# A graph network's first segment sums with factors and marks in PSUM, and three long column walks written out without the ring

## Chip, cores and metric

One Trainium2 chip, one core, one launch. The metric is the device time in microseconds of one execution. The program works on 25,000 edges (padded to E = 25,088 slots, 128 partitions x T = 196 columns) and 100,000 nodes (padded to NR) with rows of D = 32 numbers in f32.

## The reference, cut to what matters

```
x = layernorm(x + appnp(x, src, dst))        # 10 steps over the same graph
x = layernorm(x + attention(x, w, src, dst)) # softmax over the edges of each dst
x = layernorm(x + tensor_product(x, weight, rel, src, dst))
x = layernorm(x + two_gcn_layers(x, src, dst))

def appnp(feat, src, dst):
    deg  = segment_sum(1, dst)
    norm = where(deg > 0, deg ** -0.5, 0)
    for _ in range(10):
        h = h * norm
        h = segment_sum(h[src], dst) * norm
        h = 0.9 * h + 0.1 * feat
```

The edges are sorted by dst. Only nodes that are a dst of some edge have incoming sums; all other nodes pass through layers that need nothing but their own row.

## The kernel before, in words

SBUF holds one edge slot per partition and column: partition p has the slots T*p to T*p + 195. Rows for the slots lie in tiles of 196 x 32 numbers per partition (xd: the row of the slot's dst; xs: of its src; bufA, bufB, bufN; bufG, with room for 196 x RW numbers, RW = 34).

Rows are fetched by indirect DMAs on POOL (GpSimd), one for each column: 128 rows, one per partition, by an index column. One queue issues them one after the other, so a walk over 196 columns is 196 instructions. There are two forms. **Written out**: `own_rows` (line 646), `fetch` (659) and `put` (664) unroll their loop over columns and address the tiles directly. **Through the ring**: `gather` (on SP from line 491, on POOL line 617 to 627) and `scatter` (629 to 639) are loops over groups of U = 14 columns. SP copies 14 index columns into `ring_idx[h]` (line 494), POOL waits for them and issues 14 gathers into `ring_rows[h]` (line 624), SP waits until all have landed and copies them to their place in bufG (line 499). Two halves h alternate. The scatter does it the other way round: SP stages indices and rows (lines 601, 602), POOL issues 14 writes to `out` (line 636). Three walks take this form in this run: the node records into bufG, the second layer's source rows, and the final writes.

Order of the work:

1. Degrees are counted with PE; SP and ScalarE write `node_records` (row, slot, degree) to HBM. POOL meanwhile fetches 90 columns of xd.
2. "Dense rounds" on PE, DVE and ScalarE compute all nodes that need no neighbours. Beside them POOL gathers the records of all src nodes into bufG: `gather(0, rec, RW)`, then 24 columns of xd (`own_rows(IDLE[0])`).
3. DVE clears xs (line 1363) for zeros which ScalarE's queue writes to HBM, waits for the records, picks candidates (`greatest`), waits for the zeros to be stored, copies the rows out of the records to xs (line 1604), makes the factors (1606 to 1613), multiplies into bufN, transposed to (d j) (line 1619), copies bufN to bufA (1620) and runs `segment_sums`: a scan over 32 x 196 with marks `contf` (line 1382, bf16), a product on PE that hands on the carry from partition to partition, and 32 instructions that add it (`add_carries`, line 1370). Then it makes the bytes of the candidates' ids in `x_bytes` (bf16), compares them with `x_iota` and multiplies (1652, 1654, 1657).
4. POOL meanwhile fetches 64 columns of `cand_feeders`, 4 more of xd, then, each behind a result of DVE, the edge records, rows and slots of the short list. DVE decides a path; in this run the short one. Seven small steps follow on PE and DVE, then the tenth sum over all edges and the first layer norm, in PARTS = 5 parts of 42 columns (28 in the last).
5. Attention (`layer_rows(0)`: 46 + 46 indirect DMAs), the tensor product (the ring's second walk beside DVE's loop over 14 groups, from line 2015), two GCN layers (`layer_rows(1)`, `(2)`), a layer norm in five parts, and the scatter of 196 columns to `out`.

The order is written by hand; semaphores alone hold it. In step 3, DVE runs in order: a wait ahead of line 1604 holds all that is behind it. ScalarE, behind the square roots of the factors, has nothing until the first layer norm. POOL issues in order too.

## Time and profile before

| | |
|---|---|
| median of 3 runs | 2254.58 us (2254.18 to 2255.11) |
| the profiled execution | 2252.2 us |
| its span | 2250.4 us |
| busy: DVE, POOL, PE, ScalarE | 1350.4, 1334.5, 810.1, 346.4 us |
| chain that ended last | POOL 44%, DVE 21%, issue 19%, DMA 7%, PE 6% |

A timeline row gives the start from the span's start, the busy time, the engine, the line, the operation, the tiles (written <- read) and, in brackets, how long the engine sat idle before it and what ended that. A row with "x32" is 32 instructions in a row.

### The profile page before, as it was taken

How to read it: one execution, taken by the hardware profiler on the slowest of the kernel's cores; microseconds unless marked ns; L12 is line 12 of the kernel's file. 1: busy time of each engine (PE TensorE's matmuls, PEld its weight loads, DVE VectorE, ACT ScalarE, POOL GpSimd, SP SyncE). 2: the span in 40 equal slices, each digit the busy share in tenths (PEclk: the TensorE clock that was granted, in tenths of full speed). 3: DMA queues.
4: the chain of work that ended last, by engine and by line, in shares of the span. 5: the costliest groups of instructions: out<-in, count | busy, mean ns of one | idle time of the engine just before them, and what ended most of it. 6: DMA issues, size and time to landing. Idle time of an engine off the chain costs nothing.

```text
span 2250.4 us, 11815 instructions
## 1 busy us (share of the span) xinstructions
PE 810.1 (36%) x2563; PEld 412.5 (18%) x2563; DVE 1350.4 (60%) x1897; ACT 346.4 (15%) x456; POOL 1334.5 (59%) x1261
## 2 busy tenths in 40 slices
PE   9718999701000450000007777772000683000000
PEld 2204555301000210000003333330000562000000
DVE  9927888686120329992988999999931931290000
ACT  0045565400000000210011010100300352010000
POOL 7846777788777778474027777100374047357776
PEclk9958999955555575555555555555555797555555
DMA  3193444431000020101022212000101010100100
GB/s 104 38 392 128 130 133 130 118 129 58 2 8 8 12 69 8 64 13 65 0 69 50 46 44 44 27 16 0 63 13 66 25 40 13 64 20 26 29 26 15
DMA packets 74627, 129.57 MB, mean 58 GB/s; under 512 B 32541, under 2 KB 57758, under 8 KB 72166
## 3 DMA queue, kind: packets, MB, share of 16 engines
q1 hardware_dynamic: 24214, 69.63, 8.1%
q0 software_dynamic: 40064, 18.67, 6.0%
q10 hardware_dynamic: 10320, 40.98, 5.0%
q14 instruction: 23, 0.19, 0.0%
q8 instruction: 6, 0.10, 0.0%
HBM read 61.47 MB, written 57.58 MB: 53 GB/s over the span
## 4 chain that ended last, share of the span: by engine, by line
POOL 44%; DVE 21%; issue 19%; DMA 7%; PE 6%; ACT 1%; DVEq 1%; SPq 0%; POOLq 0%; ACTq 0%; PEldq 0%
POOL ring_rows L624 9%; POOL out L636 7%; POOL xd L646 6%; POOL bufG L659 6%; POOL landing L664 6%; PE ps L743 4%; POOL cand_feeders L659 4%; DVE bufB L2067 3%; DMA xs<-in_x 2%; DVE bufN L2079 2%; POOL messages L664 1%; DVE bufB L1382 1%; PE ps L940 1%; POOL short_slots L664 1%; DVE bufA L1370 1%
## 5 line engine op out<-in xcount | busy, mean ns | idle before, releaser
L659 POOL DMA_INDIRECT bufG<-edge_table,x_src_i x138 | 132.7, 962 | 359.9 <-DMA edge_table<-xd 217.3
L907 PE MATMUL ps<-w2c_sb,bufN 65*128 65x384 f32 x392 | 266.3, 864 | 151.2 <-DVEq L2078 80.3
L646 POOL DMA_INDIRECT xd<-in_x,dst_i x196 | 262.9, 1341 | 62.0 <-issue 59.1
L624 POOL DMA_INDIRECT ring_rows<-edge_table,ring_idx x196 | 191.3, 976 | 175.8 <-DMA ring_idx<-src_slot_i 115.6
L636 POOL DMA_INDIRECT out<-ring_rows,ring_idx x196 | 195.6, 998 | 105.2 <-issue 58.1
L624 POOL DMA_INDIRECT ring_rows<-node_records,ring_idx x196 | 197.6, 1008 | 99.5 <-issue 61.1
L907 PEld LDWEIGHTS ps<-w2c_sb,bufN 65*128 65x128 f32 x392 | 124.7, 331 | 291.7 <-issue 180.4
L664 POOL DMA_INDIRECT landing<-bufG,x_own_i x138 | 133.8, 969 | 42.0 <-issue 42.0
L1477 DVE TENSOR_TENSOR xs<-xs,bufG 128x1344 f32<-128x1344 f32 (+1 forms) x15 | 22.0, 1465 | 191.9 <-DMA bufG<-landing 190.6
L824 PE MATMUL ps<-bufB,link_f 128*128 128x32 f32 x10 | 3.2, 412 | 358.9 <-DVEq L1549 264.5
L2079 DVE TENSOR_REDUCE bufN<-bufB 128x64 f32<-128x1024 f32 x98 | 117.1, 1206 | 0.0
L1070 ACT ACTIVATE bufA<-xd 128x1344 f32<-128x1344 f32 (+1 forms) x15 | 18.6, 1246 | 594.2 <-DVE xd L1411 538.3
L659 POOL DMA_INDIRECT cand_feeders<-feeders,cand_slot_i x64 | 91.1, 1424 | 19.5 <-issue 19.5
L743 PE MATMUL ps<-xs 128*128 128x512 bf16 x392 | 91.8, 390 | 5.5 <-DVE xs L1207 5.5
L1115 ACT ACTIVATE bufN<-bufN,b_sb,w_sb 64x896 f32<-64x896 f32 x28 | 31.7, 1133 | 316.8 <-PEq L911 295.9
L891 PE MATMUL ps<-diag,ones 128*128 128x128 f32 x2 | 0.8, 500 | 212.4 <-DVE diag L1917 212.4
L2067 DVE TENSOR_TENSOR bufB<-ps,bufN 128x256 f32<-128x256 f32 x196 | 72.7, 411 | 0.0
L824 PEld LDWEIGHTS ps<-bufB,link_f 128*128 128x128 f32 x10 | 2.5, 312 | 360.5 <-DVEq L1549 264.8
L1206 DVE TENSOR_SCALAR xs<-count_up,ta 128x512 bf16<-128x512 int16 x196 | 67.3, 343 | 1.1 <-PE ps L743 1.0
L2062 DVE TENSOR_TENSOR bufB<-ps,bufN 128x512 f32<-128x512 f32 x98 | 66.6, 680 | 1.7
L790 PE MATMUL ps<-bufN,gw_sb 128*128 128x512 f32 x104 | 52.5, 629 | 25.3 <-ACT bufN L1003 13.8
L1207 DVE TENSOR_SCALAR xs<-count_up,tb 128x256 bf16<-128x256 int16 x196 | 54.9, 280 | 0.0
(454 smaller groups left out, 2182.0 us busy)
## 6 DMA issues: line engine op xcount, KB each, us to landing
bufB<-in_x ACTq DMA_DIRECT2D x27, 512.0 KB, 3.5
out<-bufB ACTq DMA_DIRECT2D x25, 512.0 KB, 2.7
edge_table<-xd SPq DMA_DIRECT2D x12, 672.0 KB, 3.0
bufG<-landing SPq DMA_DIRECT2D x12, 672.0 KB, 5.9
node_records<-bufA SPq DMA_DIRECT2D x4, 1700.0 KB, 9.7
node_records<-bufG SPq DMA_DIRECT2D x4, 1700.0 KB, 9.8
bufN<-in_wt_cols ACTq DMA_DIRECT2D x30, 224.0 KB, 3.4
bufG<-in_x SPq DMA_DIRECT2D x4, 1600.0 KB
```

What stands on the lines that cost most here:

```text
L624: pool.indirect_dma_start(ring_rows[:, h, c * width:(c + 1) * width], None, table, bass.IndirectOffsetOnAxis(ap=ring_idx[:, h, c:c + 1], a ...
L636: pool.indirect_dma_start(table, bass.IndirectOffsetOnAxis(ap=ring_idx[:, h, c:c + 1], axis=0), ring_rows[:, h, c * width:(c + 1) * width] ...
L646: pool.indirect_dma_start(xd[:, c, :], None, x[0:NR, :], bass.IndirectOffsetOnAxis(ap=dst_i[:, c:c + 1], axis=0)).then_inc(xd_landed if c ...
L659: pool.indirect_dma_start(dest(c), None, table, bass.IndirectOffsetOnAxis(ap=idx[:, c:c + 1], axis=0)).then_inc(landed, 16)
L664: pool.indirect_dma_start(table, bass.IndirectOffsetOnAxis(ap=idx[:, c:c + 1], axis=0), rows(c), None).then_inc(done, 16)
L743: ins = mm(ps[:, a, 0:LOW], hot_high[k][:, a * P:(a + 1) * P], hot_low[k], start=start, stop=stop)
L907: mm(ps[:, k % 6, 0:R_DIM], hid[s][:, c * P:(c + 1) * P], w2c_sb[:], start=True, stop=True).then_inc(r_ready, 1)
L1206: V.tensor_scalar(hot_low[k], count_up[:], ta[:, col], None, ALU.is_equal).then_inc(hot_ready, 1)
L1207: V.tensor_scalar(hot_high[k], count_up[:, 0:2 * P], tb[:, col], None, ALU.is_equal).then_inc(hot_ready, 1)
L2062: note(V.tensor_tensor(prods[q % 3][:, :, 0:4 * MM].rearrange("p c (k f) -> p c k f", k=2 * MULT), rr[:, :, 0:4 * MM].rearrange("p c (k f) ...
L2067: multiplied[q] = note(V.tensor_tensor(prods[q % 3][:, :, (4 + 2 * o) * MM:(6 + 2 * o) * MM].rearrange("p c (u f) -> p c u f", u=MULT), rr ...
L2079: summed[q] = note(V.tensor_reduce(sums[:, 2 * q:2 * q + 2].rearrange("p c m u -> p c (m u)"), prods[q % 3].rearrange("p c (k f) -> p c k ...
```

## The change

- New names: `lots` cuts the 32 d's of a (d j) tile into lots of 7 (the last of 4); `marks_ps[g]` are three PSUM banks for the marks of lot g (banks 0 to 2 and 3 to 5 in turn); `by_ps` and `infirst_ps` lie in bank 6; `x_bytes` moves to bank 0 as f32.
- ScalarE: behind the dense rounds it copies the marks of lots 0 and 1 to PSUM; behind the factors it waits for the zeros to be stored, copies the rows from the records to xs, then copies each lot of bufA to bufN and brings the marks of the lots to come.
- DVE: the multiply reads the records in bufG and `by_ps` and writes bufA; the scan runs lot by lot with marks from PSUM; the adds read `infirst_ps`. It waits for the copy of the rows only before it overwrites bufG, no longer for the zeros.
- POOL: the record walk, the second layer's walk and the final writes are written out, and address bufG, `src_i`, `src_slot_i`, `node_i` and xd directly. Their waits are on `rec_out`, `table_stored` and `state_ready`, which SP waited on before. SP's part of them is gone.

```diff
+        LOT = 7
+        lots = [slice(d * T, min(d + LOT, D) * T) for d in range(0, D, LOT)]
+        marks_ps = [ps[:, 3 * (g % 2):3 * (g % 2) + 3, :].rearrange("p a b -> p (a b)")[:, 0:lot.stop - lot.start]
+                    for g, lot in enumerate(lots)]
+        by_ps, infirst_ps = ps[:, 6, 0:T], ps[:, 6, 256:256 + T]
+        x_bytes = ps[:, 0, 0:6 * K1].rearrange("p (f k) -> p f k", k=K1)
...
-        x_bytes = sb("x_bytes", [P, 6, K1], BF16)
...
@@ sync
-            for i in range(2):
-                sp.wait_ge(rec_out[i], 16 * 4)
-
-            gather(0, src_i, bufG, RW)
...
-                if k == 1:
-                    gather(H, src_slot_i, bufG, D)
-                else:
+                if k != 1:
                     layer_rows(k // 2)
...
-            dense_stored(sp)
-            for g in range(GROUPS):
-                h = g % 2
-                if g >= 2:
-                    sp.wait_ge(scattered[h], 16 * U * (g // 2))
-
-                sp.wait_ge(state_ready, (g * U) // part(0).stop + 1)
-                sp.dma_start(ring_idx[:, h, :], node_i[:, g * U:(g + 1) * U]).then_inc(out_staged[h], 16)
-                sp.dma_start(ring_rows[:, h, 0:U * D], xd_flat[:, g * U * D:(g + 1) * U * D]).then_inc(out_staged[h], 16)
...
@@ gpsimd
-            gather(0, rec, RW)
+            pool.wait_ge(loaded, 16 * LOADS)
+            for i in range(2):
+                pool.wait_ge(rec_out[i], 16 * 4)
+            for c in range(T):
+                pool.indirect_dma_start(bufG[:, c * RW:(c + 1) * RW], None, rec,
+                                        bass.IndirectOffsetOnAxis(ap=src_i[:, c:c + 1], axis=0)).then_inc(
+                                            records_landed, 16)
...
-            gather(H, tables[2], D)
+            pool.wait_ge(table_stored, 16 * (1 + 2 * PARTS))
+            for c in range(T):
+                if c % U == 0 and c >= 2 * U:
+                    pool.wait_ge(landed[c // U % 2], 16 * U * (c // U // 2))
+                pool.indirect_dma_start(bufG[:, c * D:(c + 1) * D], None, tables[2],
+                                        bass.IndirectOffsetOnAxis(ap=src_slot_i[:, c:c + 1], axis=0)).then_inc(
+                                            landed[c // U % 2], 16)
...
-            scatter(0, out, D)
+            dense_stored(pool)
+            for c in range(PARTS):
+                pool.wait_ge(state_ready, c + 1)
+                for j in range(part(c).start, part(c).stop):
+                    pool.indirect_dma_start(out, bass.IndirectOffsetOnAxis(ap=node_i[:, j:j + 1], axis=0),
+                                            xd[:, j, :], None).then_inc(scattered, 16)
...
@@ scalar
+            act_e.wait_ge(d_done, ROUNDS)
+
+            def bring_marks(g):
+                if g >= 2:
+                    act_e.wait_ge(marks_used, g - 1)
+                A(marks_ps[g], flat2(contf[:])[:, lots[g]], ACT.Copy).then_inc(marks_ready, 1)
+
+            for g in range(2):
+                bring_marks(g)
             act_e.wait_ge(zeros_ready, 1)
...
+            act_e.wait_ge(zeroed, 48)
+            A(xs[:], G_rec[:, :, 0:D], ACT.Copy).then_inc(rows_kept, 1)
+            act_e.wait_ge(scaled_made, 1)
+            for g, lot in enumerate(lots):
+                A(bufN[:, lot], bufA[:, lot], ACT.Copy).then_inc(scaled_kept, 1)
+                if 1 <= g < len(lots) - 1:
+                    bring_marks(g + 1)
             layer_norm(flat(xd[:]), bufA[:])
...
@@ vector
-            def add_carries(last_step):
+            def add_carries(last_step, marks=infirst[:]):
 
                 for d in range(D):
-                    step = V.scalar_tensor_tensor(out=A_jd[:, :, d], in0=infirst[:], scalar=carry[:, d:d + 1],
+                    step = V.scalar_tensor_tensor(out=A_jd[:, :, d], in0=marks, scalar=carry[:, d:d + 1],
                                                   in1=B_dj[:, d, :], op0=ALU.mult, op1=ALU.add)
...
-            gathered(0)
+            dve.wait_ge(records_landed, 16 * T)
...
-            dve.wait_ge(zeroed, 48)
-            link(V.tensor_copy(xs[:], G_rec[:, :, 0:D]))
             dve.wait_ge(act_out, 1)
-            link(V.tensor_tensor(tb[:], scale_s[:], act[:], ALU.mult))
-            link(V.tensor_tensor(scale_s[:], tb[:], tb[:], ALU.mult))
+            link(V.tensor_tensor(by_ps, scale_s[:], act[:], ALU.mult))
+            link(V.tensor_copy(infirst_ps, infirst[:]))
+            link(V.tensor_tensor(scale_s[:], scale_s[:], by_ps, ALU.mult))
             link(V.tensor_scalar(scale_s[:], scale_s[:], 0.9, None, ALU.mult))
...
             dense_stored(dve)
-            link(V.tensor_tensor(N_dj, turned(xs[:]), bd(tb[:]), ALU.mult))
-            link(V.tensor_copy(bufA[:], bufN[:]))
-            n_carry[0] = 3
-            segment_sums()
+            link(V.tensor_tensor(A_dj, G_rec[:, :, 0:D].rearrange("p j d -> p d j"), bd(by_ps), ALU.mult))
+            dve.sem_inc(scaled_made, 1)
+            for g, lot in enumerate(lots):
+                dve.wait_ge(marks_ready, g + 1)
+                V.tensor_tensor_scan(bufB[:, lot], marks_ps[g], bufA[:, lot], 0.0, ALU.mult, ALU.add).then_inc(
+                    marks_used, 1)
+            dve.wait_ge(marks_used, len(lots))
+            dve.sem_inc(tail_ready, 1)
+            n_carry[0] = 4
+            dve.wait_ge(carry_ready, 4)
+            dve.wait_ge(scaled_kept, len(lots))
+            add_carries(link, infirst_ps)
             dve.sem_inc(table_ready, 1)
+            dve.wait_ge(rows_kept, 1)
...
-                    dve.wait_ge(copied[h], 16 * (GROUPS // 2 + 1) + 16 * i)
+                    dve.wait_ge(landed[h], 16 * U * i + 16 * U)
```

## Rows read from the trace of the kernel before

**Rows 1.** Timeline of POOL: start us, us, engine, line, what, [idle before <-releaser].
```profile
446.04 3.87 POOL L646 DMA_INDIRECT xd<-in_x,dst_i  x1 [0.31 <-issue]
...
467.83 0.94 POOL L646 DMA_INDIRECT xd<-in_x,dst_i  x1 [0.30 <-DMA feeders<-lnv]
469.08 3.75 POOL L646 DMA_INDIRECT xd<-in_x,dst_i  x1 [0.31 <-issue]
...
475.66 13.54 POOL L646 DMA_INDIRECT xd<-in_x,dst_i  x1 [0.30 <-issue]
489.51 13.59 POOL L659 DMA_INDIRECT cand_feeders<-feeders,cand_slot_i  x1 [0.30 <-issue]
...
522.84 8.29 POOL L659 DMA_INDIRECT cand_feeders<-feeders,cand_slot_i  x1 [0.30 <-issue]
531.43 2.95 POOL L659 DMA_INDIRECT cand_feeders<-feeders,cand_slot_i  x1 [0.30 <-issue]
...
598.91 0.94 POOL L659 DMA_INDIRECT cand_feeders<-feeders,cand_slot_i  x1 [0.30 <-issue]
```

**Rows 2.** Timeline of DVE in the same stretch, same columns.
```profile
468.57 3.45 DVE L1604 COPY xs<-bufG 128x6272 f32<-128x6272 f32 x1 [4.79 <-DMA short_slots<-xs]
...
474.85 10.78 DVE L1619 TENSOR_TENSOR bufN<-xs,tb 128x6272 f32<-128x6272 f32 x1 [0.22 <-DVE per_edge L1613]
...
489.12 13.22 DVE L1382 TENSOR_TENSOR_SCAN bufB<-contf,bufA 128x6272 f32<-128x6272 bf16 x1
...
503.07 12.41 DVE L1370 SCALAR_TENSOR_TENSOR bufA<-infirst,ps,bufB 128x196 f32<-128x196 f32 x32 [0.73 <-PE ps L824]
...
533.61 13.00 DVE L1657 TENSOR_TENSOR bufB<-bufG,x_bytes 128x2944 bf16<-128x2944 bf16 x4
```

**Rows 3.** Timelines of DVE and POOL: DVE instructions with a PSUM input, gathers beside them.
```profile
97.43 1.22 DVE L1216 TENSOR_TENSOR_SCAN xs<-ones,ps 128x512 f32<-128x512 f32 x1 [0.79 <-PEq L754]
...
97.76 0.94 POOL L646 DMA_INDIRECT xd<-in_x,dst_i  x1 [0.30 <-issue]
...
1987.50 2.41 DVE L1531 TENSOR_TENSOR bufA<-xs,ps 128x1344 f32<-128x1344 f32 x1
...
1988.61 0.97 POOL L636 DMA_INDIRECT out<-ring_rows,ring_idx  x1 [0.30 <-issue]
```

**Rows 4.** Groups by line and form, ScalarE: busy us, mean ns, idle before.
```profile
L1070 ACT ACTIVATE bufA<-xd 128x1344 f32<-128x1344 f32 x12 | 15.8, 1320 | 584.0 <-DVE xd L1411 529.1 <-DVEq L1402 54.9
```

**Rows 5.** Chain that ended last, at the starts of four walks: start us, us, what.
```profile
173.21 6.22 DMA node_records<-bufG
...
1156.46 2.87 DMA edge_table<-xd
...
1184.96 2.24 DMA bufG<-ring_rows
...
1605.31 0.26 issue
...
1980.07 1.57 DVE xd L2155
```

**Rows 6.** Timelines of POOL and DVE at the same starts.
```profile
182.03 0.94 POOL L624 DMA_INDIRECT ring_rows<-node_records,ring_idx  x1 [38.33 <-DMA ring_idx<-src_i]
...
1161.89 0.98 POOL L624 DMA_INDIRECT ring_rows<-edge_table,ring_idx  x1 [114.69 <-DMA ring_idx<-src_slot_i]
...
1187.57 0.62 DVE L2037 TENSOR_TENSOR bufN<-bufG,act 128x448 f32 x1 [11.86 <-DMA bufG<-ring_rows]
...
1985.40 0.97 POOL L636 DMA_INDIRECT out<-ring_rows,ring_idx  x1 [44.36 <-DMA ring_rows<-xd]
```

**Rows 7.** Waits of POOL for issue: us in total, times, longest us.
```profile
POOL ring_rows L624 <- issue: 121.4, 387, 2.0
...
POOL xd L646 <- issue: 59.1, 194, 0.3
POOL out L636 <- issue: 58.1, 186, 1.7
```

More of the change, by code:

```diff
@@ L361, in gnn_kernel @@
         rec_out = [sem(f"rec_out{i}") for i in range(2)]
-        staged = [sem(f"staged{i}") for i in range(2)]
+        records_landed, scattered = sem("records_landed"), sem("scattered")
         landed = [sem(f"landed{i}") for i in range(2)]
-        copied = [sem(f"copied{i}") for i in range(2)]
-        out_staged = [sem(f"out_staged{i}") for i in range(2)]
-        scattered = [sem(f"scattered{i}") for i in range(2)]
         pool_tick = sem("pool_tick")
@@ L384, in gnn_kernel @@
         cand_landed = sem("cand_landed")
+        marks_ready, marks_used, rows_kept, scaled_made, scaled_kept = (
+            sem(n) for n in ("marks_ready", "marks_used", "rows_kept", "scaled_made", "scaled_kept"))
         erec_ready = sem("erec_ready")
@@ L489, in _, with gather @@
                 sp.dma_start(gw2_sb[HID * r:HID * (r + 1), a, D * q:D * (q + 1)], gcn_w2).then_inc(attr_loaded, 16)
-            def gather(first, idx, dest, width, staged=staged, landed=landed, copied=copied):
+            def gather(first, idx, dest, width, staged=g_staged, landed=g_landed, copied=g_copied):
                 def stage(c, h):
@@ L562, in _ @@
                     sp.wait_ge(g_stored, 16 * (it + 1))
-                    gather(it * H, src_slot_i, bufG, D, g_staged, g_landed, g_copied)
+                    gather(it * H, src_slot_i, bufG, D)
             def layer_rows(l):
@@ L571, in layer_rows @@
                 with sp.Else():
-                    gather((APPNP_STEPS - 1 + l) * H, src_slot_i, bufG, D, g_staged, g_landed, g_copied)
+                    gather((APPNP_STEPS - 1 + l) * H, src_slot_i, bufG, D)
             xd_flat = xd[:].rearrange("p j d -> p (j d)")
@@ L615, in _, with gather @@
             pool.wait_ge(iota_done, 5)
-            def gather(first, table, width, staged=staged, landed=landed):
+            def gather(first, table, width, staged=g_staged, landed=g_landed):
                 with pool.Fori(0, H) as g:
@@ L627, in gather @@
                             ).then_inc(landed[h], 16)
-            def scatter(first, table, width):
-                with pool.Fori(0, H) as g:
-                    for h in range(2):
-                        pool.wait_ge(out_staged[h], 32 * (first + g + 1))
-                        pool.sem_inc(pool_tick, 1)
-                        for c in range(U):
-                            pool.indirect_dma_start(
-                                table, bass.IndirectOffsetOnAxis(ap=ring_idx[:, h, c:c + 1], axis=0),
-                                ring_rows[:, h, c * width:(c + 1) * width], None,
-                            ).then_inc(scattered[h], 16)
             column = [0]
@@ L705, in _ @@
                 with pool.Fori(0, APPNP_STEPS - 1) as it:
-                    gather(it * H, tables[0], D, g_staged, g_landed)
+                    gather(it * H, tables[0], D)
             def layer_rows(l, table, stored):
@@ L721, in layer_rows @@
                 with pool.Else():
-                    gather((APPNP_STEPS - 1 + l) * H, table, D, g_staged, g_landed)
+                    gather((APPNP_STEPS - 1 + l) * H, table, D)
             layer_rows(0, tables[1], 1 + PARTS)
-            gather(H, tables[2], D)
+            pool.wait_ge(table_stored, 16 * (1 + 2 * PARTS))
[5 more added lines that the diff above has]
+                                            landed[c // U % 2], 16)
             layer_rows(1, tables[3], 1 + 3 * PARTS)
             layer_rows(2, tables[4], 1 + 4 * PARTS)
-            scatter(0, out, D)
+            dense_stored(pool)
[4 more added lines that the diff above has]
+                                            xd[:, j, :], None).then_inc(scattered, 16)
             pool.wait_ge(s_base_put, 16 * K2)
-            for h in range(2):
-                pool.wait_ge(scattered[h], 16 * U * H)
+            pool.wait_ge(scattered, 16 * T)
         @block.tensor
@@ L1449, in layer_norm @@
                 dve.wait_ge(scaled, n + PARTS)
-            def gathered(n):
-                for h in range(2):
-                    dve.wait_ge(copied[h], 16 * (GROUPS // 2) * (n + 1))
             def leaves_only():
```

2 lines of the change are left out of this document (removed).

## The prediction

> **What bounds the kernel now.** I read the page's chain first: POOL holds 44% of it, DVE 21%, and POOL lines of indirect DMAs lead. I then read POOL's timeline, stretch by stretch, and laid DVE's beside it. A POOL gather has a base rate: 0.94 us busy and 0.30 us to the next, 1.2475 us as a period. From 446.04 to 598.91 POOL issues 20 gathers of line 646 and 64 of line 659 and waits for no data that is late [rows 1]. The 83 periods between them would take 103.5 us. They took 152.9, so 49.3 us is excess, and nearly all of it lies in ten gathers. Their durations fit DVE's instructions [rows 1, 2]. The 3.75 us gather ends 0.8 us after the copy of line 1604. The 13.54 us one spans the multiply (1619) and the copy (1620); it ends at 489.2, where the scan begins. The 13.59 us one spans the scan (1382). The 8.29 us one and five of 2.95 to 2.96 us belong to the comparisons and multiplies of the marked ids (1652 to 1657). All of these take both inputs from SBUF, or are copies from SBUF to SBUF. Next to a DVE instruction with one input in PSUM, POOL is not held: a gather of 0.97 us inside a 2.41 us multiply, one of 0.94 us inside a 1.22 us scan [rows 3]. POOL is the bound here, since DVE idles until the last candidate lands and everything behind it (edge records, short slots, paths, layers) hangs on that landing.
>
> The Trainium skill, "SBUF — State Buffer", section "Who interferes with whom", says that a multiply of two SBUF tensors takes only the shared pair's read side, which descriptor writing, as it infers, does not need. The rows speak against using it here, since a scan of that kind held one gather for 13.59 us; by that inference only the two copies' share would come back, and the time would be that of rival A, 2235 us.
>
> **Step 1, the first sums.** The multiply now reads records in bufG and factors in PSUM, the copy to bufN goes to ScalarE in five lots, the copy to xs goes to ScalarE, the scan reads marks from PSUM, and so do the adds of the carries; the bytes of the ids lie in PSUM too. I sum the excess of each by its POOL row minus 0.94: copy of line 1604 2.8; multiply and second copy 12.6; scan 12.65; ids 7.35 and 5 x 2.0 = 10.05; small ones under the adds 0.75 (what the excess leaves). Together 46.2 us. What stays is the memset of line 1363 (3.87 - 0.94 = 2.9) and 0.2 of small ones. Bounds: nothing of an item comes back if the new form still holds POOL, and at most all 49.3 us. I take 46.2, because rows 3 have both a multiply and a scan of the new form.
>
> Does DVE become late? DVE was at 463.8 when it began to wait 4.79 us for the zeros [rows 2]; that wait leaves DVE. The small operations up to line 1619 took 2.8 us, with one short copy more 3.1; so the multiply starts at 466.9 and, at 10.8 us, ends at 477.7. (The new source has rows of 34 numbers and its factors come from PSUM; between 6.7, the rate of 1.07 ns an element of the straight forms, and 10.8, I keep 10.8.) The scan in five lots costs 13.2 plus 0.8 for four more starts and the waits; the scan of 512 columns out of PSUM ran at 2.4 ns a column, fixed part included, against 2.1 in the long one [rows 2, 3]. After a carry of 0.7 and 12.4 of adds DVE is at 504.9, against 515.5 before, and the marked ids end at 536 instead of 546.6. POOL's walk, as worked out below, lands at about 552. So DVE has 16 us to spare; its 3.4 and 3.5 us of copies earn nothing themselves.
>
> ScalarE takes the wait for the zeros (until 468.57 on DVE). Queued behind it are the copy of the rows, then the lots and the marks of lots 2 to 4. At 1.32 us for 1344 columns [rows 4] the rows' copy of 6272 takes 6.2 and ends at 474.8, 2.9 us ahead of the multiply's end. A lot costs 1.35 us of copy and 1.35 of marks against 2.9 of scan, so neither delays DVE. The first two lots' marks are made while DVE does the memset. Cost nothing; if the zeros came 3 us later, the two ready lots (5.8 us) would still cover it.
>
> **Step 2, the record walk (196 gathers).** Before, SP saw the last record land, copied indices to the ring, and only then POOL began: landing at 173.21 + 6.22 = 179.43, start at 182.03 [rows 5, 6]. A written-out walk starts 0.26 us behind its landing, as that of the third table at 1605.31 [rows 5]. So it starts at 179.7: 2.3 us gained. Within the walk the ring never held POOL: behind its first gather each wait is an issue gap [rows 7]. The last copies from the ring into bufG end under the memset; nothing. The looped walks show issue gaps of up to 2.0 us in the gathers and 1.7 in the writes, one in each of the three walks, while 194 written-out gathers never waited more than 0.3 [rows 7]. I count the gap of this walk as gone: 1.7 us, bounds 0 and 1.7. The held gathers inside this walk come from the dense rounds and stay.
>
> POOL's new walk thus reaches the last candidate at 598.91 - 2.3 - 1.7 - 46.2 = 548.7. It needs the feeders stored, which was the case by 467.83 [rows 1], and the candidates chosen; POOL comes there at 470, so neither holds it. **Gain of steps 1 and 2: 50.2 us.** What is late next is still POOL, through edge records and paths; the phase between POOL and DVE is the same there, so nothing comes back or is lost.
>
> **Step 3, the second layer's gather.** Before, the table landed at 1156.46 + 2.87 = 1159.33 and POOL started at 1161.89; start now 1159.6, 2.3 us gained. The first fourteen had landed when SP's copy began at 1184.96; its 2.24 us stood between them and DVE's first multiply at 1187.57 [rows 5, 6]. That is now a bare wait, 2.65 us gained. DVE had been idle 11.86 us and the row names this DMA, not PE, so both parts count: **4.95 us**. Thereafter a group costs POOL 17.5 us (14 periods) and DVE more, which only here waits for rows, so the gap in this walk and its end are hidden.
>
> **Step 4, the scatter.** The first part is ready at 1980.07 + 1.57 = 1981.64; SP then staged indices and rows, and POOL started at 1985.40 [rows 5, 6]. Straight from xd it starts at 1981.9: 3.5 us. The gap of 1.7 goes to 0.3: 1.4. Starting earlier it meets one more of DVE's last sums: -0.3. **4.6 us**, bounds 2.9 and 5. The period of 1.27 is POOL's own in both forms. Later parts are ready long before POOL comes to them (42 writes are 53 us), and SP's and POOL's queues hold no other work behind these waits.
>
> **Sum.** 50.2 + 4.95 + 4.6 = 59.8 us. The profiled execution took 2252.2 us (span 2250.4), giving 2192.4 (span 2190.6). The median of the three runs is 2254.6, 2.4 above the profiled one; with that, **2195 us**.
>
> **Rivals.**
> A: POOL is still held by the multiply, the scan, the adds and the ids, whatever lies in PSUM, and only the two copies' share returns: 2.8 and, of the 13.54, the 3.4 of the second copy, 6.2 together. With 13.6 us of starts and gaps (2.3 + 1.7 + 4.95 + 4.6) that gives 2254.6 - 19.8 = 2235. For it: part of a gather's hold is a guess as to the instruction. Against it: rows 3. Chance 4%.
> B: DVE becomes the bound. It happens if operands in PSUM slow its multiply, scan, adds and ids (10.8 + 13.2 + 12.4 + 25 = 61 us) by over 16 us. Twice as slow, DVE ends 45 us behind POOL's landing, and the whole gains 15: 2240. Against: the multiply of rows 3 with PSUM takes 1.8 ns an element where the long one of SBUF takes 1.7. Chance 4%.
> C, slower: written-out walks cost POOL's instruction supply, at each of the 392 DMAs of steps 2 and 4, which are on the path. From 0.15 us each it decides (59.8 / 392); at 0.2 us the time is 2195 + 78 = 2273. For it: 588 more instructions written out. Against: 0.30 us is the gap of L646, written out, and of L624, looped, alike. Chance 2%.
>
> **Numbers.** The forecast has 90%. Within it: the gaps stay (+3.1), the memset holds POOL between nothing and its 5.3 us (-2.9 to +2.4), small operations hold POOL a little (+3), the spread of runs 0.5. That is 2191 to 2204; with some room for phase effects in the dense rounds (POOL starts 2.3 us earlier against them, 14 us of holds lie there), 2188 to 2207. Rivals A to C, one in ten, stay outside. Faster by over 0.2% (4.5 us, about what a measurement of this kernel can tell from no change) 0.96; within 0.2% 0.01; slower 0.03.
>
> **What would show it.** In the changed profile: no POOL gather over 2 us between the memset and the last candidate; the last candidate at 548 to 550 and DVE idle ahead of it by some 15 us; POOL's record walk starting 0.3 us behind the last record; DVE's first group of the second layer 5 us closer to the table's landing; the first write within 0.4 us of the first ready part. Holds of 10 us or more at the multiply or scan would make it wrong (A); so would DVE working when the last candidate lands (B), or POOL gaps over 0.35 us throughout (C).

## The result, and the profile after

After the change the kernel takes 2202.14 us (median of 4 runs, 2201.40 to 2203.62) against 2254.39 us before (4 runs): a ratio of 0.9769, 95% interval 0.9754 to 0.9784, or 52 us less. The forecast was 2195 us, so some 7 us of the forecast gain did not come. The profiled execution took 2201.67 us with a span of 2199.9 us, 50.5 us shorter than the span before. Against the 59.8 us of the forecast, which was summed up from one execution's rows, that is 9.3 us too little. The medians show only 7 of them, since the forecast put 2.4 us between the profiled execution and the median, and here they lie 0.5 us apart.

The page of the changed kernel, section 4 (the chain that ended last) and the three written-out walks in section 5:

```profile
POOL 52%; issue 19%; DVE 17%; PE 5%; DMA 5%; ACT 1%; DVEq 0%; SPq 0%; POOLq 0%; ACTq 0%; PEldq 0%
...
L711 POOL DMA_INDIRECT bufG<-edge_table,src_slot_i x196 | 192.1, 980 | 173.3 <-DMA edge_table<-xd 112.3
...
L633 POOL DMA_INDIRECT bufG<-node_records,src_i x196 | 199.8, 1020 | 97.7 <-issue 62.4
L720 POOL DMA_INDIRECT out<-xd,node_i x196 | 196.1, 1000 | 103.5 <-issue 62.1
```

POOL now has a larger share of a shorter chain: nothing replaced it as the bound. The first sums, on POOL's timeline (compare [rows 1]):

```profile
444.53 5.04 POOL L622 DMA_INDIRECT xd<-in_x,dst_i  x1 [0.30 <-issue]
...
467.62 0.94 POOL L622 DMA_INDIRECT xd<-in_x,dst_i  x1 [0.30 <-DMA feeders<-lnv]
...
478.86 0.95 POOL L641 DMA_INDIRECT cand_feeders<-feeders,cand_slot_i  x1 [0.30 <-issue]
...
555.02 0.94 POOL L641 DMA_INDIRECT cand_feeders<-feeders,cand_slot_i  x1 [0.30 <-issue]
```

And on DVE's (compare [rows 2]):

```profile
466.80 11.96 DVE L1621 TENSOR_TENSOR bufA<-bufG,ps 128x6272 f32<-128x6272 f32 x1 [0.22 <-DVE per_edge L1615]
478.90 13.41 DVE L1625 TENSOR_TENSOR_SCAN bufB<-ps,bufA 128x1372 f32<-128x1372 f32 x5
493.10 12.48 DVE L1378 SCALAR_TENSOR_TENSOR bufA<-ps,bufB 128x196 f32<-128x196 f32 x32 [0.79 <-PE ps L816]
...
512.04 8.69 DVE L1663 TENSOR_TENSOR bufG<-ps,x_iota 128x8192 bf16<-128x8192 f32 x1
...
524.02 12.99 DVE L1668 TENSOR_TENSOR bufB<-bufG,ps 128x2944 bf16<-128x2944 bf16 x4
...
558.20 0.23 DVE L1673 SCALAR_TENSOR_TENSOR cand_col<-cand_feeders,cand_col 128x64 f32<-128x64 f32 x1 [21.18 <-DMA cand_feeders<-feeders,cand_slot_i]
```

DVE's instructions are about as long as before (the multiply is longer, 11.96 us instead of 10.78), yet every gather beside them takes 0.94 to 0.98 us. The ten long gathers of [rows 1] have become one, the 5.04 us one behind the memset. The last candidate starts at 555.02 instead of 598.91, and DVE idles 21.18 us for it. From the first short gather behind the record walk to that candidate it was 157.87 us (441.04 to 598.91) and is 112.98 (442.04 to 555.02): **44.89 us less**, most of the whole.

The three starts and the two longer gaps, on POOL's timeline (compare [rows 6]):

```profile
179.48 0.94 POOL L633 DMA_INDIRECT bufG<-node_records,src_i  x1 [35.26 <-DMA node_records<-bufG]
...
334.61 0.94 POOL L633 DMA_INDIRECT bufG<-node_records,src_i  x1 [3.31 <-issue]
...
1115.86 0.98 POOL L711 DMA_INDIRECT bufG<-edge_table,src_slot_i  x1 [112.27 <-DMA edge_table<-xd]
...
1933.22 0.97 POOL L720 DMA_INDIRECT out<-xd,node_i  x1 [41.45 <-DVE xd L2166]
...
2086.00 0.97 POOL L720 DMA_INDIRECT out<-xd,node_i  x1 [2.98 <-issue]
```

DVE's first group of the second layer, in its timeline (compare the third of [rows 6]):

```profile
1138.54 0.63 DVE L2048 TENSOR_TENSOR bufN<-bufG,act 128x448 f32 x1 [6.84 <-DMA bufG<-edge_table,src_slot_i]
```

The walks start earlier behind what they wait for, but two of them became longer: from the record walk's first gather to the first short gather behind it, it took 259.01 us before and takes 262.56 now; from the scatter's first write to its last, 255.42 and 257.19. Each stands still once "for issue" (it waits for nothing that the profile shows), and that one gap grew from 2.02 to 3.31 us and from 1.68 to 2.98 us. The list of POOL's waits (us in total, times, longest) has them against [rows 7]:

```profile
POOL bufG L633 <- issue: 62.4, 195, 3.3
POOL out L720 <- issue: 62.1, 195, 3.0
POOL bufG L711 <- issue: 61.1, 195, 2.0
```

The balance in the spans: start of the record walk +2.55, its length -3.55, sums and candidates +44.89, second layer's start +5.30, start of the scatter +2.94, its length -1.77; the stretches between them differ by 0.3 us or less. That is 50.4 of the 50.5.

### The profile page after: what moved, and what is told of

It reads as the page before. It is cut to its first block, busy times and chain, and to the rows that moved or that the text cites. A ratio compares the mean times of both kernels' runs of the same rounds, so it can differ in the third digit from the quotient of the medians.

```text
span 2199.9 us, 11501 instructions
## 1 busy us (share of the span) xinstructions
PE 803.9 (37%) x2563; PEld 409.1 (19%) x2563; DVE 1345.4 (61%) x1900; ACT 363.9 (17%) x467; POOL 1294.3 (59%) x1261
## 4 chain that ended last, share of the span: by engine, by line
POOL 52%; issue 19%; DVE 17%; PE 5%; DMA 5%; ACT 1%; DVEq 0%; SPq 0%; POOLq 0%; ACTq 0%; PEldq 0%
POOL bufG L633 9%; POOL out L720 9%; POOL bufG L711 8%; POOL bufG L641 6%; POOL xd L622 6%; POOL landing L646 6%; PE ps L735 4%; POOL cand_feeders L641 3%; DMA xs<-in_x 2%; DVE bufB L2078 1%; POOL messages L646 1%; DVE bufB L1390 1%; POOL short_slots L646 1%; DVE bufA L1378 1%; POOL e_t L641 1%
## 5 line engine op out<-in xcount | busy, mean ns | idle before, releaser
L711 POOL DMA_INDIRECT bufG<-edge_table,src_slot_i x196 | 192.1, 980 | 173.3 <-DMA edge_table<-xd 112.3
L622 POOL DMA_INDIRECT xd<-in_x,dst_i x196 | 249.7, 1274 | 61.6 <-issue 59.1
L633 POOL DMA_INDIRECT bufG<-node_records,src_i x196 | 199.8, 1020 | 97.7 <-issue 62.4
L720 POOL DMA_INDIRECT out<-xd,node_i x196 | 196.1, 1000 | 103.5 <-issue 62.1
L641 POOL DMA_INDIRECT cand_feeders<-feeders,cand_slot_i x64 | 60.4, 944 | 19.5 <-issue 19.5
```

The lines of the kernel that those rows point to most:

```text
L622: pool.indirect_dma_start(xd[:, c, :], None, x[0:NR, :], bass.IndirectOffsetOnAxis(ap=dst_i[:, c:c + 1], axis=0)).then_inc(xd_landed if c ...
L633: pool.indirect_dma_start(bufG[:, c * RW:(c + 1) * RW], None, rec, bass.IndirectOffsetOnAxis(ap=src_i[:, c:c + 1], axis=0)).then_inc(recor ...
L641: pool.indirect_dma_start(dest(c), None, table, bass.IndirectOffsetOnAxis(ap=idx[:, c:c + 1], axis=0)).then_inc(landed, 16)
L711: pool.indirect_dma_start(bufG[:, c * D:(c + 1) * D], None, tables[2], bass.IndirectOffsetOnAxis(ap=src_slot_i[:, c:c + 1], axis=0)).then_inc(
L720: pool.indirect_dma_start(out, bass.IndirectOffsetOnAxis(ap=node_i[:, j:j + 1], axis=0), xd[:, j, :], None).then_inc(scattered, 16)
```

## The experiments

**The theory** was the prediction's: a DVE instruction that takes two operands from SBUF, or copies from SBUF to SBUF, holds the indirect DMA that POOL is issuing, and one operand in PSUM (or the copy on ScalarE) frees it. The text calls that a hold, and what a held gather takes beyond its usual 0.94 us its excess. **Rivals**: the gain comes from the written-out walks; it comes from work taken off DVE. Ratios below are each to runs of the kernel before on the same chip (their medians 2252.4 to 2253.6 us); the changed kernel's was 0.9769, to 2254.39 us. Differences in us to the changed kernel are of medians, and so carry the 0.8 to 2.0 us between those medians of the kernel before; where it matters, the difference by the ratios stands beside.

### The change in two halves

The first kernel is the one before with the first sums of the change alone (the marks, the factors and the ids' bytes in PSUM, the copies on ScalarE), all three walks still through the ring.

> The kernel before with the first sums of after alone; the three long walks keep their loops, their index ring and their staging. Theory (an instruction of VectorE that reads two operands from SBUF, or copies SBUF to SBUF, holds POOL's indirect DMAs; one operand in PSUM or the copy on ScalarE frees them): the 44.9 us of the short gathers' stretch comes from this part alone, so some 2209 us (2205 to 2213), no hold of POOL over 1 us in the stretch but behind the memset of L1371. Rival (the gain comes from the written-out walks, which spare SP's staging during the sums): the stretch stays as before, 2250 us or more. Second rival (the work removed from VectorE in that stretch makes it early): the same time as the first, but then POOL's idle time there is for waits on VectorE, which this run also shows.

Measured: 2205.01 us (2204.73 to 2206.21), ratio 0.9788 (0.9771 to 0.9804). The only hold left in the stretch is again the memset's:

```profile
446.77 3.79 POOL L655 DMA_INDIRECT xd<-in_x,dst_i  x1 [0.30 <-issue]
```

The second is the one before with the walks alone:

> The kernel before with the three walks written out alone; the first sums stay in SBUF. Theory: the walks are worth what the trace of after shows beside the sums: second layer's start +5.3, record walk's start +2.5, scatter's start +2.9, less 3.5 of the record walk and 1.8 of the scatter walk, so -5.5 us, 2249 us (2245 to 2252), with the gap ahead of the 114th DMA at 3 us in the record and the scatter walk. Rival (the written-out walks cost POOL per instruction, which after hides under something): 2255 us or more. Rival (they carry the gain): below 2240 us.

Measured: 2248.11 us (2246.92 to 2250.25), ratio 0.9981 (0.9971 to 0.9990). Its trace keeps the long gathers and has the long gap, on POOL's timeline:

```profile
333.83 0.94 POOL L624 DMA_INDIRECT bufG<-node_records,src_i  x1 [3.19 <-issue]
...
474.72 13.55 POOL L613 DMA_INDIRECT xd<-in_x,dst_i  x1 [0.30 <-issue]
488.57 13.59 POOL L613 DMA_INDIRECT xd<-in_x,dst_i  x1 [0.30 <-issue]
```

The halves add up: 2.12% and 0.19% against 2.31% for both. The rival of the walks falls; they are worth 4.8 us, not the 13.6 of the forecast.

### One operand at a time back into SBUF

Three kernels put one operand each back into SBUF, the fourth one copy back onto DVE. DVE does the same work but for a copy in the last two. In the first two the operand in SBUF is bf16 and the one in PSUM f32, so they change the type too; in the third both are f32, and only the place differs.

```diff
@@ the ids' byte sums
-        x_bytes = ps[:, 0, 0:6 * K1].rearrange("p (f k) -> p f k", k=K1)
+        x_bytes = sb("x_bytes", [P, 6, K1], BF16)
```

> After, with the byte sums of the ids kept in SBUF (bf16) again in place of PSUM. Theory of the SBUF operands: POOL is held once for some 8.3 us behind the product of L1634 and some 3 us behind each of five fused steps, so 15 to 23 us longer, 2217 to 2225 us. Rival (VectorE's length is what matters, not where the operand lies): the instructions of VectorE keep their lengths, it has 21 us of idle time ahead of the last candidate, so 2202 us within 2.

Measured: 2218.85 us (2218.46 to 2220.05), ratio 0.9851 (0.9835 to 0.9868), 16.7 us more than the changed kernel. Timelines of POOL, then of DVE:

```profile
512.27 8.52 POOL L641 DMA_INDIRECT cand_feeders<-feeders,cand_slot_i  x1 [0.30 <-issue]
521.10 2.95 POOL L641 DMA_INDIRECT cand_feeders<-feeders,cand_slot_i  x1 [0.30 <-issue]
524.35 2.97 POOL L641 DMA_INDIRECT cand_feeders<-feeders,cand_slot_i  x1 [0.30 <-issue]
```

```profile
511.28 8.69 DVE L1663 TENSOR_TENSOR bufG<-x_bytes,x_iota 128x8192 bf16<-128x8192 bf16 x1
520.01 3.23 DVE L1665 TENSOR_TENSOR bufG<-x_bytes,x_iota 128x2944 bf16<-128x2944 bf16 x1
523.27 13.00 DVE L1668 TENSOR_TENSOR bufB<-bufG,x_bytes 128x2944 bf16<-128x2944 bf16 x4
```

The DVE rows have the same durations as with PSUM (8.69, 3.23, 12.99 us), and the gather that starts inside the 8.69 us one now ends 0.8 us behind its end. The excess over 0.94 us of the six long gathers is 7.58 + 10.07 = 17.65 us.

```diff
@@ the scan's marks
-                V.tensor_tensor_scan(bufB[:, lot], marks_ps[g], bufA[:, lot], 0.0, ALU.mult, ALU.add).then_inc(
+                V.tensor_tensor_scan(bufB[:, lot], contf[:].rearrange("p d j -> p (d j)")[:, lot], bufA[:, lot], 0.0, ALU.mult, ALU.add).then_inc(
```

> After, with the scan's marks read from the bf16 tile in SBUF in place of PSUM, in the same five lots; ScalarE still makes its copies of the marks. Theory: a scan with both operands in SBUF holds POOL for its length, 13 us in all over five lots, 2212 to 2217 us. Rival (only the copies SBUF to SBUF and what runs in a fast mode of VectorE hold; the scan, which has no such mode, does not): 2202 us within 2.

Measured: 2209.60 us (2207.71 to 2210.13), ratio 0.9806 (0.9789 to 0.9822), 7.5 us more. I had put 10 to 15 us; POOL's timeline shows why it is less:

```profile
480.92 2.57 POOL L641 DMA_INDIRECT cand_feeders<-feeders,cand_slot_i  x1 [0.31 <-issue]
483.80 2.60 POOL L641 DMA_INDIRECT cand_feeders<-feeders,cand_slot_i  x1 [0.30 <-issue]
486.70 2.60 POOL L641 DMA_INDIRECT cand_feeders<-feeders,cand_slot_i  x1 [0.30 <-issue]
489.61 2.60 POOL L641 DMA_INDIRECT cand_feeders<-feeders,cand_slot_i  x1 [0.30 <-issue]
492.51 1.38 POOL L641 DMA_INDIRECT cand_feeders<-feeders,cand_slot_i  x1 [0.30 <-issue]
```

One gather gets through behind the end of every lot, so five lots cost 11.75 - 5 x 0.94 = 7.05 us, where the one long scan of [rows 2] cost 12.65. The hold is there for the scan too; cutting a holding instruction into pieces gives a part of it back.

```diff
@@ the multiply's factors (and one small copy, by_ps to tb)
+            link(V.tensor_copy(tb[:], by_ps))
...
-            link(V.tensor_tensor(A_dj, G_rec[:, :, 0:D].rearrange("p j d -> p d j"), bd(by_ps), ALU.mult))
+            link(V.tensor_tensor(A_dj, G_rec[:, :, 0:D].rearrange("p j d -> p d j"), bd(tb[:]), ALU.mult))
```

> After, with the sums' product at L1621 reading its factors from an SBUF tile (a copy of the ones in PSUM, made by one more small copy of VectorE). Theory: both operands in SBUF hold POOL for the product's length less one gather, some 10 us, 2210 to 2213 us, with one indirect DMA of over 10 us. As the scan's run gave back only what lay inside each lot, no more than this one hold is expected. Rival (a hold needs an instruction whose input and output are both packed in fast form; the product reads rows of 34 values and does not): 2202 us within 2.

Measured: 2212.96 us (2211.60 to 2213.21), ratio 0.9823 (0.9807 to 0.9839), 10.8 us more. POOL's timeline, then DVE's:

```profile
467.27 12.27 POOL L622 DMA_INDIRECT xd<-in_x,dst_i  x1 [0.30 <-DMA feeders<-lnv]
```

```profile
466.82 11.95 DVE L1622 TENSOR_TENSOR bufA<-bufG,tb 128x6272 f32<-128x6272 f32 x1 [0.22 <-DVE per_edge L1616]
```

One gather spans the multiply; its excess is 11.3 us. The strided rows (34 numbers apart) do not prevent the hold, and the multiply's length, 11.95 us against 11.96, does not explain it. Here both places hold f32, so the type of the operand is no rival for the multiply; for the scan and the ids it was not varied alone.

```diff
@@ the copy of the scaled rows, five lots on ScalarE before
-                A(bufN[:, lot], bufA[:, lot], ACT.Copy).then_inc(scaled_kept, 1)
...
+            link(V.tensor_copy(bufN[:], bufA[:]))
...
-            dve.wait_ge(scaled_kept, len(lots))
```

> After, with the copy of the scaled rows (SBUF to SBUF, 6272 values a partition) on VectorE as one copy in place of five on ScalarE. Theory: it holds POOL for its length less one gather, 3 to 6 us, so 2205 to 2208 us; VectorE's later end (some 4 us against 21 us of idle time ahead of the last candidate) costs nothing. Rival (the time goes by VectorE's load): VectorE has slack, so no change, 2202 us within 1.5. Second rival (ScalarE's copies share the port too, and after already pays for them): faster than after.

Measured: 2203.95 us (2202.94 to 2204.18), ratio 0.9785 (0.9770 to 0.9801). By the medians that is 1.8 us more, by the ratios 3.6; their intervals overlap, so the times alone can't tell it from the changed kernel. The hold itself can be read, on POOL's timeline and DVE's, and is 2.6 us of excess:

```profile
478.05 3.58 POOL L641 DMA_INDIRECT cand_feeders<-feeders,cand_slot_i  x1 [0.30 <-issue]
```

```profile
478.07 3.44 DVE L1622 COPY bufN<-bufA 128x6272 f32<-128x6272 f32 x1
```

The rival of DVE's load falls with these four: DVE idled 20 to 39 us ahead of the last candidate in each, and the time still went up by 16.7, 7.5, 10.8 and 1.8 us by the medians (18.5, 8.3, 12.2 and 3.6 by the ratios), about what POOL's rows show as excess (17.65, 7.05, 11.3, 2.6). Two parts of the change were not undone by themselves: the copy of the rows on ScalarE and the marks of the adds in PSUM, which the forecast had at 2.8 and 0.75 us.

### The hold that the change left

```diff
@@ vector
-            dve.wait_ge(rec_copied, 8)
-            V.memset(xs[:], 0.0).then_inc(zeros_ready, 1)
@@ scalar, ahead of the first marks
+            act_e.wait_ge(rec_copied, 8)
+            A(xs[:].rearrange("p j d -> p (j d)"), flat2(contf[:]), ACT.Copy, scale=0.0).then_inc(zeros_ready, 1)
```

> After, with the tile of zeros (xs, L1371) filled by ScalarE (a bf16 tile scaled by zero) in place of VectorE's memset, ahead of its two copies of marks. Theory: the memset's hold of 5.04 us on one gather becomes a gather of 0.97 us, 4 us less, 2198 us (2196 to 2199), as no write of ScalarE holds POOL. Rival (a hold comes with any large write of SBUF, whichever engine writes): the hold stays, 2202 us. Second rival: ScalarE's longer fill (some 5.5 us) delays the zeroed tables and with them the kept rows and the scan, which VectorE's 21 us of slack take.

Measured: 2194.84 us (2194.53 to 2196.02, 5 runs), ratio 0.9746 (0.9732 to 0.9760): 7.3 us less than the changed kernel by the medians, more than the 4 expected; by the ratios it is 5.2 us, and their intervals still overlap a little. Timeline of POOL over the 5.43 us in which ScalarE writes the zeros (from 441.57):

```profile
442.15 0.94 POOL L622 DMA_INDIRECT xd<-in_x,dst_i  x1 [0.30 <-issue]
443.39 0.95 POOL L622 DMA_INDIRECT xd<-in_x,dst_i  x1 [0.30 <-issue]
444.64 0.94 POOL L622 DMA_INDIRECT xd<-in_x,dst_i  x1 [0.30 <-issue]
445.89 1.02 POOL L622 DMA_INDIRECT xd<-in_x,dst_i  x1 [0.30 <-issue]
```

This large write of ScalarE held none of them. Of the 6.9 us by which the span is shorter, the hold is 4.1 and the earlier landing of the records 0.8; the record walk was 1.6 us shorter in this run. That is within its spread: from its first gather to its last it took 259.8 to 261.3 us in the eight traces that have this walk in this form, and the changed kernel's was the longest.

The same was then done for the bf16 copy of the marks (194.87 us, 3.43 us long in this run), beside which one gather of the record walk took 4.12 us: ScalarE makes it ahead of the zeros.

```diff
@@ vector
-                    link(V.tensor_copy(contf[:], bd(cont[:])))
@@ scalar, ahead of the zeros
             act_e.wait_ge(rec_copied, 8)
+            A(contf[:], cont[:].unsqueeze(1).to_broadcast([P, D, T]), ACT.Copy).then_inc(contf_made, 1)
+            act_e.wait_ge(contf_made, 1)
```

> The run with zeros on ScalarE, and the bf16 marks (a copy of 6272 values a partition from SBUF to SBUF, 3.43 us of VectorE at 195 us, behind which one gather of the record walk took 4.12 us) made by ScalarE as well, just ahead of the zeros. Theory: that gather takes 0.97 us, 3.15 us less, 2191.7 us (2190 to 2193.5), ScalarE's 5.4 us more ahead of the zeros being taken by the 12.9 to 14.7 us that it idles before the kept rows and by VectorE's slack of about 20 us ahead of the last candidate. Rival (the record walk's held gathers are made up for later, as the walk is bound by its landings): 2194.8 us, as without this part.

Measured: 2193.68 us (2191.18 to 2195.31), ratio 0.9733 (0.9719 to 0.9746). By the trace the gather now takes 1.06 us instead of 4.12 and the walk is 3.5 us shorter than in the run before. The whole is only 1.2 us shorter, since in this execution the records landed 2.3 us later; the two ratios can't be told apart. Some holds stay on the path: 25 gathers of this record walk are longer than 1.1 us, by 8.6 us in all, and 7.6 us of that end with the dense rounds' multiplies of `bufB` and `stats`, both in SBUF. No run changed those.

### The gap inside the long walks

In before and after alike each walk of 196 stands still exactly once, ahead of its 114th DMA: 1.7 to 2.0 us in every looped walk, 1.9 to 2.0 in the written-out one that waits for its groups, 3.0 to 3.8 (over this study's runs) in the two that do not wait for their own DMAs to land. The first of the kernels on this question runs the columns of the record walk, and of each part of the scatter, backwards.

> After, with the record walk's columns in falling order (195 to 0) and each part of the scatter walk's columns reversed within itself; the second layer's walk is left as it was, as a control. It asks where the gap of 2 to 3 us ahead of the 114th indirect DMA of each 196-column walk comes from. If from the count of DMAs in the walk: the gap stays ahead of the 114th DMA of the record walk (column 82) and its length stays 3.3 us. If from the columns (the rows that column 113 or its neighbours name, the padding from column 108 on): it moves to the record walk's 83rd DMA or so (column 113), or goes. The time stays 2202 us within 3.

Measured: 2201.29 us (2 runs), the time of the changed kernel. The gap stayed ahead of the 114th, now column 82, so neither columns nor padding make it. Timeline of POOL:

```profile
333.22 0.94 POOL L633 DMA_INDIRECT bufG<-node_records,src_i  x1 [3.70 <-issue]
```

The next kernel issues 24 short gathers ahead of the record walk, and gives the scatter the waits of the second layer's walk:

> After, with two changes that probe the gap ahead of the 114th DMA: the 24 short gathers that follow the record walk are issued ahead of it, behind the same wait, and the scatter walk waits for its own landings of two groups of 14 earlier, as the second layer's walk does. If the gap counts the DMAs since POOL last stood idle, it stays ahead of the 114th DMA of the run, which is then column 89 of the record walk, 3.3 us long. If it counts the DMAs of the walk, or goes by the column, it moves to column 113, the 138th of the run. In the scatter walk: if the waits per group shorten it, it falls from 3.0 us to 1.7 to 2.0 us, and the gap in the second layer's walk stays at 1.9 to 2.0 us. The time is not what this run is for: 2202 us within 15, as the short gathers put the record walk's end and the sums 30 us later, against some 20 us that VectorE has idle ahead of the last candidate.

Measured: 2213.83 us (2 runs). Timeline of POOL:

```profile
217.04 0.95 POOL L623 DMA_INDIRECT xd<-in_x,dst_i  x1 [3.23 <-issue]
218.30 1.97 POOL L635 DMA_INDIRECT bufG<-node_records,src_i  x1 [0.31 <-issue]
...
368.94 0.95 POOL L635 DMA_INDIRECT bufG<-node_records,src_i  x1 [3.28 <-issue]
...
2099.56 0.96 POOL L723 DMA_INDIRECT out<-xd,node_i  x1 [1.71 <-issue]
```

Now there were two gaps in place of one. The first stands ahead of the 24th of these short gathers, which is the 114th in a row with the 90 short ones that ran before the records' wait; the second ahead of the 114th of the record walk. None of my readings had foreseen the first. Together they say: what counts is a row of DMAs of the same kind (one table, one index tile, one destination), and POOL's wait between them does not start the count anew. The waits in the scatter did shorten its gap, from 2.98 to 1.71 us.

The next kernel, built on the one with zeros and marks on ScalarE, breaks each walk after 98 columns: the record walk with the 24 short gathers, the second layer's with an iota, the scatter with one more gather into a spare tile.

> The run before it (zeros and marks made by ScalarE), with the long walks interrupted after 98 columns: the record walk by the 24 short gathers that followed it, the second layer's walk by one small iota of POOL, the scatter walk by one more gather of 128 rows into a spare tile. The gap has so far stood ahead of the 114th DMA in a row with the same table, index tile and destination, and ahead of no other (in the run with the short gathers first it came twice, at the 114th short gather and at the 114th of the record walk). If such a row of like DMAs is what counts: no gap in the record walk (3.3 us less) and none in the scatter walk (3.0 less, 1.25 more for the added gather), and the second layer's stays at 2.0 unless an instruction of another kind resets it as well, in which case 1.5 us less: 2188.6 us, or 2187.2 (2186 to 2191). If the DMAs of one table count, whatever stands between: the gaps stay ahead of the walks' own 114th DMA and the time is 2194 to 2195.5 us.

Measured: 2208.88 us (2206.98 to 2210.09), ratio 0.9806 (0.9792 to 0.9819). The gaps went where an indirect DMA of another kind stood between, and stayed at the iota. Timeline of POOL: the second layer's 114th (gap still there), the scatter's break and its 114th (no gap):

```profile
1269.90 0.94 POOL L718 DMA_INDIRECT bufG<-edge_table,src_slot_i  x1 [1.95 <-issue]
...
2070.39 0.98 POOL L728 DMA_INDIRECT spare<-in_x,dst_i  x1 [0.30 <-issue]
...
2090.80 0.97 POOL L730 DMA_INDIRECT out<-xd,node_i  x1 [0.30 <-issue]
```

My time was wrong by 20 us, for a reason that the run before had shown already: 24 gathers ahead of the last records make these land 30 us later, and POOL then stands 19.66 us ahead of the first candidate, waiting for DVE.

The last kernel keeps the break and leaves that cost out: one foreign gather in each walk, in the record walk one of the 24 short ones.

```diff
@@ record walk
             for c in range(T):
+                if c == T // 2:
+                    own_rows(1)
...
-            own_rows(IDLE[0])
+            own_rows(IDLE[0] - 1)
@@ second layer's walk, and in the same way the scatter's
+                if c == T // 2:
+                    pool.indirect_dma_start(spare[:], None, x[0:NR, :],
+                                            bass.IndirectOffsetOnAxis(ap=dst_i[:, 0:1], axis=0)).then_inc(spare_landed, 16)
```

> The run with zeros and marks on ScalarE (2193.7 us), with one indirect gather of another kind after 98 columns of each long walk: in the record walk one of its 24 short gathers (the other 23 stay behind the walk), in the second layer's walk and in the scatter walk one added gather of 128 rows into a spare tile. From the run before: an indirect DMA of another kind in between takes the gap away (3.3 us of the record walk, 3.0 of the scatter walk), an iota does not, and 24 gathers in between make the records land 30 us late, which was more than VectorE's slack. One gather in between costs no slack to speak of: record walk 3.3 us less, second layer's 2.0 less and 1.25 more, scatter 3.0 less and 1.25 more, in all 5.8 us: 2187.9 us (2186.5 to 2190). Rival (it was the walk's new shape of 98 and 98 with a block between, not the change of table): the gaps stay and the time is 2196 us, 2.5 us more for the two added gathers.

Measured: 2190.54 us (2187.53 to 2191.22, 5 runs), ratio 0.9716 (0.9702 to 0.9730), the fastest of all: 63 us under the kernel before and some 12 under the changed one. The list of POOL's waits (us in total, times, longest) has no gap left:

```profile
POOL bufG L638 <- issue: 59.4, 195, 0.3
POOL out L732 <- issue: 59.4, 195, 0.3
POOL bufG L719 <- issue: 59.4, 195, 0.3
```

From the start of the record walk to the end of the last short gather ahead of the edge records it is 3.0 us shorter than in the kernel without the breaks (369.2 against 372.3), the scatter walk 1.3 us shorter. In the second layer's stretch nothing came back though its walk is 1.2 us shorter: DVE, not POOL, sets its end. With the 1.3 us by which the record walk began earlier in this execution these make 5.6 us; 2.6 us of them went again (1.0 in the paths and layers ahead of the second layer's walk, 0.5 in its stretch, 1.1 behind the last write), and the span is 3.0 us shorter. The two ratios' intervals overlap, so the rows show this gain and the times only agree with it; the expected 5.8 us did not come in full, and what took the 2.6 us was not looked for.

## Why the prediction was right, and what in it was not

**What bounds the kernel**: right. POOL is held by DVE's instructions and nothing else came to be late; the two halves and the four kernels behind them show it separately. Of the signs that the prediction named, three missed: the last candidate started at 555.02 us and not at 548 to 550, and the record walk and the first write started 0.8 us behind what they wait for, not 0.3 and 0.4.

**Step 1, the first sums**: 46.2 us forecast, 44.9 in the trace. Of the 1.3 us, 1.2 are the memset: it was counted at the 2.9 us of [rows 1], and this time cost 4.1. The 5.3 us instruction holds what falls into it: its gather took 3.79, 3.87, 5.04, 5.05, 6.29 or 6.30 us in this study's runs, as POOL and DVE happened to stand. The forecast kept this as a bound of the range. DVE's slack was forecast at 16 us and was 21.18; DVE's own end, forecast at 536, was 537.0, and the rest is POOL coming later.

The Trainium skill's inference in "SBUF — State Buffer", section "Who interferes with whom", that descriptor writing does not need what a multiply of two SBUF tensors takes, is contradicted by this case: one gather took 12.27 us beside a multiply of two SBUF inputs, and every gather took 0.94 to 0.98 us beside the same multiply with one in PSUM. The same section's statement that an instruction with two SBUF inputs contends with a POOL instruction that reads SBUF fits the rows, if issuing an indirect DMA counts as such a read (it has an index tile in SBUF); that last step was not tested.

**Step 2, the record walk**: this is where the prediction failed. It "count[ed] the gap of this walk as gone: 1.7 us", because 194 written-out gathers had never waited more than 0.3 us. The gap did not go, it grew by 1.3 us, and that by 1.3 again in the scatter (step 4, 1.4 us counted as gained): **5.7 us of the missing 9.3 are these two gaps**. The inference from written-out gathers failed in its sample: the 194 come in rows of 90, 46, 32, 24 and 4 with others between, and none has a 114th of its kind. The start was forecast 0.26 us behind its landing, as at another walk; it was 0.82, and of the 2.55 us by which the walk began earlier, 0.8 are luck: the records landed that much earlier in this execution. And other gathers of the walk, held by the dense rounds, were longer by 2.3 us in all, which the forecast had as room for phase effects in its range, at nothing in its sum; up to 1.5 us of that is the walk's spread between executions.

**Step 3, the second layer**: 4.95 us forecast, 5.30 measured. POOL started 0.26 us behind the landing, as taken; DVE's first group came 22.94 us behind the landing instead of 28.24.

**Step 4, the scatter**: 4.6 us forecast, 1.2 measured (2.94 for the start, -1.77 for the walk). The start missed by 0.55 us as in step 2, the gap by 2.7. In the chain of waits both of these starts have 0.74 to 0.75 us of issue behind POOL's last wait where the second layer's has 0.26:

```profile
1932.44 0.04 POOLq L718
1932.48 0.74 issue
1933.22 0.97 POOL out L720
```

The chain of the kernel before has 0.75 to 0.77 us at the same point of all three looped walks, so these starts kept what they had, and only the second layer's lost it. What makes the one 0.26 and the others 0.75 was not tried.

**The rivals**: A (still held) and B (DVE the bound) would have shown a hold beside PSUM operands or a working DVE at the last candidate, and there is neither. C (written-out walks cost POOL at each DMA) falls with the walks alone, which are 4.8 us faster than before; what is left of it is one longer gap in each of the two walks that do not wait for their own landings. The range of 2188 to 2207 held the result. It had kept the gaps in as a bound at their old length; they went beyond that bound by 2.6 us, and the result lies inside by the room that the other terms had (memset, small operations, phase effects), not by a right account of the gaps. That it missed the median by 7 us and not by 9 is luck.

## What to carry to other kernels

Where POOL's indirect DMAs are on the path, look beside each long one for the DVE instruction that ends with it; give that instruction an operand in PSUM or the whole job to ScalarE, and do it for memsets and casts too, of which one each had cost 4.1 and 3.1 us by the rows after the change. A stall that comes once in a long loop is no property of the loop: find at which count it stands in every form at hand before counting it as gone. And a DMA moved ahead of another moves that one's landing; look up who waits for it (here POOL itself then stood 19.7 us) before calling the move free.

## What the runs showed of the hardware

- Ahead of the 114th indirect DMA in a row of one kind POOL stood 1.7 to 3.8 us, in loops and written out, forwards and backwards; one indirect DMA of another kind in between took it away, an iota or a wait did not. Waits per group kept it at 1.7 to 2.0 us where it was 3.0 to 3.8 without. What counts (the table, the index tile or the destination) and why was not separated.
- A scan, a multiply and a copy of DVE without a PSUM operand each held the gather that was being issued until they ended; it took 13.59, 12.27 and 3.58 us and ended 0.1 to 0.8 us behind them. A memset of 5.29 us did so too (3.79 to 6.30 us). In five lots the scan made five gathers last 2.6 us or less.
- ScalarE's copies from SBUF to SBUF of the same size (5.43 us each) held none: the gathers beside the one that wrote the zeros took 0.94 to 1.02 us.
